# Prologue stages of a tile in four consecutive steps, one load of x, loads reordered, unit 0 six steps behind tile 0, bias product moved within the step

## What was changed

The eight prologue tiles of the first batch get the same schedule of stages as the later tiles: statistics in a tile's step 0, normalisation and transposition in its step 1, maximum, exponential and low part in step 2, compression weights and entries in step 3. Tile 0 begins six steps ahead of unit 0. The rows of x are loaded once: into `acc` for the first batch, into one of two `ini` buffers for the others; `xt` only holds normalised rows. Small per-tile buffers become double. The six weight chunks of the first group are loaded before the loop, two to a step, and the other loads are put in a new order. The cast and the quantisation of input2 come two steps later, the FFN products of the first eight tiles six. The product with the value bias (`blv_out`) and the transposition of the compressed keys stand in front of the scores in the step.

```diff
-AHEAD = 8
-FIRST, LAST = -9, NU + 5
+AHEAD = 6
+FIRST, LAST = -AHEAD, NU + 5
...
-LAGS = {"load": (-1, -1), "power": (0, 0), "stats": (1, 0), "norm": (1, 1), "turn": (1, 1), "hi": (1, 1),
-        "max": (2, 2), "ew": (1, 2), "lo": (2, 2), "wm": (2, 3), "et": (2, 3), "park": (0, 3)}
-
-BLOCK_LAGS = {"kv": (3, 4), "put": (2, 3), "rope": (4, 5), "turn": (5, 6), "hi": (4, 5), "lo": (5, 6)}
+LAGS = {"stats": 0, "power": 0, "norm": 1, "turn": 1, "hi": 1, "max": 2, "ew": 2, "lo": 2, "wm": 3, "et": 3,
+        "park": 3}
+
+BLOCK_LAGS = {"kv": 4, "put": 3, "rope": 4, "turn": 5, "hi": 4, "lo": 5}
...
-    return 4 + 7 * t if t < 8 else tile_base(t) + 2
+    return 10 + 7 * t if t < 8 else tile_base(t) + 2
...
-    out = []
-    for s in range(-8, NU):
+    out = [("w", 0, c, c // 2 - AHEAD) for c in range(6)]
+    for s in range(NU):
...
-        ini = sb("ini", [128, 512])
+        ini = sb("ini", [128, 2, 512])
...
+        def rows(t):
+
+            return acc[:, t, :] if t < 8 else ini[:, t % 2, :]
+
+        def rows_loaded(e, t):
+            if t < 8:
+                e.wait_ge(S["d_a%d" % t], 16)
+            else:
+                e.wait_ge(S["d_i%d" % (t % 2)], 16 * ((t - 8) // 2 + 3))
...
+            load_acc(0)
             e.dma_start(cst[:, :], consts).then_inc(S["d_c"], 16)
-            load_x(0)
-            e.dma_start(wcb[:, :], Wcmp.rearrange("n a -> a n").broadcast_to([128, 512])).then_inc(S["d_c"], 16)
-            e.dma_start(bcm[:, :], bc(bcmp, 1)).then_inc(S["d_c"], 16)
             e.dma_start(isc[:, 0:1], bc(sc0, 1)).then_inc(S["d_c"], 16)
             e.dma_start(isc[:, 1:2], bc(sc1, 1)).then_inc(S["d_c"], 16)
             load_chunk(0)
-            load_x(1)
...
+            e.dma_start(wcb[:, :], Wcmp.rearrange("n a -> a n").broadcast_to([128, 512])).then_inc(S["d_c"], 16)
+            e.dma_start(bcm[:, :], bc(bcmp, 1)).then_inc(S["d_c"], 16)
+            load_acc(1)
+            load_chunk(1)
+            load_acc(2)
+            load_acc(3)
             e.dma_start(wkv[:, :, 0:128], Wk.rearrange("(k p) n -> p k n", p=128)).then_inc(S["d_t"], 16)
             e.dma_start(wkv[:, :, 128:256], Wv.rearrange("(k p) n -> p k n", p=128)).then_inc(S["d_t"], 16)
...
+            load_chunk(2)
+            load_acc(4)
+            load_chunk(3)
+            e.dma_start(wrow[:, 0:128], bc(qnw, 128)).then_inc(S["d_t"], 16)
+            e.dma_start(wrow[:, 128:256], bc(knw, 128)).then_inc(S["d_t"], 16)
+            e.dma_start(tA[:, 1], tabs[0]).then_inc(S["d_t"], 16)
+            e.dma_start(tB[:, 1], tabs[1]).then_inc(S["d_t"], 16)
...
+            load_chunk(4)
+            load_acc(5)
+            load_chunk(5)
+            load_bias(0)
+            load_acc(6)
+            load_acc(7)
...
-                if -2 <= s < 2:
-                    load_w2(s + 2)
-                if -5 <= s < 3:
-                    load_acc(s + 5)
+                if 0 <= s < KT:
+                    load_w2(s)
...
+                if block_at(s, "turn") is not None:
+                    turn_ck(block_at(s, "turn"))
+                if 0 <= s < 64 and s % 8 == 5:
+                    blv_out(s // 8)
                 if u2 is not None:
                     scores(u2, 0)
                     scores(u2, 1)
                 if ffn_at(s, 3) is not None:
                     ffn(ffn_at(s, 3))
-                if block_at(s, "turn") is not None:
-                    turn_ck(block_at(s, "turn"))
...
                     out_proj(u4, 0)
                     out_proj(u4, 1)
-                if u4 is not None and u4 < 64 and u4 % 8 == 0:
-                    blv_out(u4 // 8)
...
-                if -1 <= s < 3:
-                    cast_w2(s + 1)
+                if 1 <= s <= KT:
+                    cast_w2(s - 1)
...
             def norm_stats(t):
-                xs = xt[:, t % XR, :]
-                e.wait_ge(S["d_x%d" % (t % XR)], 16 * (t // XR + 1))
-                if t >= 1:
-                    e.wait_ge(S["xn"], t)
-                e.bn_stats(st[:, 0:6], xs).then_inc(S["bs"], 1)
+                rows_loaded(e, t)
+                if t >= 2:
+                    e.wait_ge(S["xn"], t - 1)
+                e.bn_stats(st[:, t % 2, 0:6], rows(t)).then_inc(S["bs"], 1)
...
             def normalise(t):
                 xs = xt[:, t % XR, :]
                 e.wait_ge(S["rstd"], t + 1)
-                e.tensor_scalar(xs, xs, st[:, 6:7], st[:, 9:10], ALU.subtract, ALU.mult).then_inc(S["xn"], 1)
+                if t >= XR:
+                    e.wait_ge(S["et"], t - XR + 1)
+                e.tensor_scalar(xs, rows(t), st[:, t % 2, 6:7], st[:, t % 2, 9:10], ALU.subtract, ALU.mult).then_inc(S["xn"], 1)
...
+                if block_at(s, "lo") is not None:
+                    lo_ck(block_at(s, "lo"))
+                if 0 <= s < 64 and s % 8 == 5:
+                    bias_row(s // 8)
...
-                if u4 is not None and u4 < 64 and u4 % 8 == 0:
-                    bias_row(u4 // 8)
...
-                if 0 <= s < KT:
-                    excess(s)
-                    rejoin(s)
-                if s == -6:
+                if 2 <= s < 2 + KT:
+                    excess(s - 2)
+                    rejoin(s - 2)
+                if s == 2 - AHEAD:
                     tables()
```

More of the change, by code:

```diff
@@ L75, in tile_base @@
     return t - AHEAD if t < 8 else 64 * (t // 8 - 1) + 5 + 7 * (t % 8)
-LAGS = {"load": (-1, -1), "power": (0, 0), "stats": (1, 0), "norm": (1, 1), "turn": (1, 1), "hi": (1, 1),
-        "max": (2, 2), "ew": (1, 2), "lo": (2, 2), "wm": (2, 3), "et": (2, 3), "park": (0, 3)}
-BLOCK_LAGS = {"kv": (3, 4), "put": (2, 3), "rope": (4, 5), "turn": (5, 6), "hi": (4, 5), "lo": (5, 6)}
+LAGS = {"stats": 0, "power": 0, "norm": 1, "turn": 1, "hi": 1, "max": 2, "ew": 2, "lo": 2, "wm": 3, "et": 3,
+        "park": 3}
+BLOCK_LAGS = {"kv": 4, "put": 3, "rope": 4, "turn": 5, "hi": 4, "lo": 5}
 def tile_at(s, stage):
     for t in range(NTT):
-        if tile_base(t) + LAGS[stage][t >= 8] == s:
+        if tile_base(t) + LAGS[stage] == s:
             return t
@@ L93, in block_at @@
     for k in range(NTT // 4):
-        if tile_base(4 * k + 3) + BLOCK_LAGS[stage][k >= 2] == s:
+        if tile_base(4 * k + 3) + BLOCK_LAGS[stage] == s:
             return k
@@ L118, in weight_chunks @@
 def weight_chunks():
-    out = []
-    for s in range(-8, NU):
+    out = [("w", 0, c, c // 2 - AHEAD) for c in range(6)]
+    for s in range(NU):
         gi, i = s // 8, s % 8
-        if i == 3 and gi >= 0:
+        if i == 3:
             out += [("o", gi, 0, s), ("o", gi, 1, s)]
@@ L176, in build @@
         t2 = sb("t2", [128, 2, 2, 64])
-        tA = sb("tA", [128, NT, 2, 64])
-        tB = sb("tB", [128, NT, 2, 64])
+        tA = sb("tA", [128, 2, NT, 64])
+        tB = sb("tB", [128, 2, NT, 64])
         cA = sb("cA", [128, 2, 64])
@@ L192, in build @@
         q8 = sb("q8", [128, QR, 512], BF16)
-        a8 = sb("a8", [128, NT, 512], F8)
-        b8 = sb("b8", [128, NT, 512], F8)
+        a8 = sb("a8", [128, NT + 1, 512], F8)
+        b8 = sb("b8", [128, NT + 1, 512], F8)
         qa = sb("qa", [128, 512], BF16)
@@ L207, in build @@
         cst = sb("cst", [128, C_N])
-        a8w = sb("a8w", [128, 512], F8)
-        b8w = sb("b8w", [128, 512], F8)
         onef = sb("onef", [128, 128])
@@ L215, in build @@
         dg = sb("dg", [128, 128])
-        eg = sb("eg", [128, 128])
+        eg = sb("eg", [128, 2, 128])
         wm = sb("wm", [128, 32])
         sm = sb("sm", [128, 16])
-        st = sb("st", [128, 12])
+        smt = sb("smt", [128, 2, 12])
+        st = sb("st", [128, 2, 12])
         mh = sb("mh", [128, 4])
@@ L251, in f32, with slot8 @@
             return ap.bitcast(F32)
+        def rows(t):
[5 more added lines that the diff above has]
+                e.wait_ge(S["d_i%d" % (t % 2)], 16 * ((t - 8) // 2 + 3))
+        def slot8(t):
+            return min(t, NT)
         def bc(ap, n):
@@ L272, in run_sync @@
         def run_sync(e):
[L273 to L277, removed]
             def load_chunk(q):
@@ L321, in load_w2 @@
             def load_w2(kt):
-                if kt:
-                    e.wait_ge(S["c8"], kt)
-                e.dma_start(ini[:, :], W2[kt * 128:(kt + 1) * 128, :]).then_inc(S["d_2"], 16)
+                if kt >= 2:
+                    e.wait_ge(S["c8"], kt - 1)
+                e.dma_start(ini[:, kt % 2, :], W2[kt * 128:(kt + 1) * 128, :]).then_inc(S["d_i%d" % (kt % 2)], 16)
             def load_ini(t):
-                if t == 8:
+                if t < 10:
                     e.wait_ge(S["c8"], KT)
                 else:
-                    e.wait_ge(S["d_is"], 16 * (t - 8))
-                e.dma_start(ini[:, :], x[t // 8, (t % 8) * 128:(t % 8 + 1) * 128, :]).then_inc(S["d_i"], 16)
+                    e.wait_ge(S["d_is"], 16 * (t - 9))
+                e.dma_start(ini[:, t % 2, :], x[t // 8, (t % 8) * 128:(t % 8 + 1) * 128, :]).then_inc(
+                    S["d_i%d" % (t % 2)], 16)
```

(112 more changed lines are left out.)

## The program it belongs to

```python
x = L0_attn_hidden_states
xn = _layernorm(x, axis=-1)
x = x + attn(xn, ...) + ffn(xn, input2, scale, scale1)

# attn, in short
q  = apply_rope(rmsnorm(xn @ Wq + bq, qn_w), pos)
w_cmp = softmax((xn @ Wcmp + bcmp).reshape(B, C, 4))          # C = 256
entries = einsum('bcr,bcrh->bch', w_cmp, xn.reshape(B, C, 4, 512))
ck = apply_rope(rmsnorm(entries @ Wk + bk, kn_w), block_ends); cv = entries @ Wv + bv
ctx_sparse = top-8 softmax of mask(q @ ck.T * scale), times cv
lk = apply_rope(rmsnorm(xn @ Wlk + blk, kn_w), pos); lv = xn @ Wlv + blv
ctx_local = softmax of band_mask(q @ lk.T * scale) over the last 128 keys, times lv
attn = ((ctx_sparse + ctx_local) * 0.5) @ Wo + bo

# ffn: (xn * scale) and (input2 * scale1) rounded to float8_e4m3fn, then multiplied
```

## Where the time went without the edit

| what | value |
| --- | --- |
| median of 3 runs | 2682.16 us (2679.52 to 2686.39) |
| the profiled execution | 2679.63 us, span 2677.8 us |
| TensorE matmul busy | 2583.0 us (96% of the span) |
| VectorE busy | 2031.8 us (76%) |
| ScalarE busy | 1680.7 us (63%) |
| GpSimd busy | 1489.1 us (56%) |
| TensorE busy in the first two of 40 slices of the span, in tenths | 3, 6 |
| TensorE busy in each of the other 38 slices, in tenths | 9 (90% or more) |

### Profiler output for the unedited kernel

The page is one execution under the profiler, slowest core; times in us unless marked ns, Lnnn a source line. Parts: engine busy times, 40 slices in busy tenths (PEclk is TensorE's granted clock), DMA queues, the critical chain, the costliest instruction groups (busy, mean ns, idle before and its releaser), DMA issues. The chain is left out here.

```text
span 2677.8 us, 58382 instructions
## 1 busy us (share of the span) xinstructions
PE 2583.0 (96%) x16648; PEld 2311.9 (86%) x16648; DVE 2031.8 (76%) x7785; ACT 1680.7 (63%) x5845; POOL 1489.1 (56%) x2518
## 2 busy tenths in 40 slices
PE   3699999999999999999999999999999999999999
PEld 2588888888898888899988888889989999999998
DVE  5587778877778777888877777878777777777766
ACT  2465666666666666666666666666666666666665
POOL 2365555655567555556556656555556655555543
PEclk9799999999999999999999999999999999999999
DMA  4211110112232111111132111111113111111000
GB/s 108 71 37 48 56 48 30 51 48 60 68 99 72 48 53 52 52 46 47 52 114 93 48 45 47 50 52 54 51 51 124 57 32 34 36 33 33 29 17 33
DMA packets 158866, 145.97 MB, mean 55 GB/s; under 512 B 18898, under 2 KB 118740, under 8 KB 158548
## 3 DMA queue, kind: packets, MB, share of 16 engines
q1 hardware_dynamic: 158548, 142.24, 17.2%
HBM read 114.93 MB, written 27.26 MB: 53 GB/s over the span
## 5 line engine op out<-in xcount | busy, mean ns | idle before, releaser
L1186 POOL TENSOR_TENSOR t<-raw,tB 128x128 f32<-128x128 f32 x512 | 255.8, 519 | 653.5 <-DVE raw L808 653.2
L1156 POOL TENSOR_TENSOR r<-ss,mh 128x4 f32<-128x4 f32 x256 | 287.7, 1124 | 329.6 <-DVE ss L829 328.7
L440 PE MATMUL bQK<-wh,xh 128*128 128x512 f32 x1024 | 430.9, 421 | 0.0
L670 ACT ACTIVATE P<-P,nm,r 128x256 f32<-128x256 f32 (+1 forms) x512 | 300.9, 588 | 192.7 <-DVE nm L873 176.9
L442 PE MATMUL bQK<-wh,xl 128*128 128x512 f32 x1024 | 403.7, 394 | 0.0
L441 PE MATMUL bQK<-wl,xh 128*128 128x512 f32 x1024 | 403.4, 394 | 0.0
L664 ACT ACTIVATE raw<-raw,r 128x128 f32<-128x128 f32 x512 | 177.8, 395 | 354.1 <-POOL r L1156 294.9
L655 ACT ACTIVATE junk<-raw 128x128 bf16<-128x128 f32 x1024 | 305.7, 319 | 1.6 <-DVE raw L808 1.6
L458 PE MATMUL bVC<-wh,xl 128*128 128x256 f32 x1024 | 290.8, 284 | 0.0
L456 PE MATMUL bVC<-wh,xh 128*128 128x256 f32 x1024 | 290.4, 284 | 0.0
L457 PE MATMUL bVC<-wl,xh 128*128 128x256 f32 x1024 | 290.4, 284 | 0.0
(11 more groups left out here) (157 smaller groups left out, 7573.8 us busy)
## 6 DMA issues: line engine op xcount, KB each, us to landing
wr<-in_Wq SPq DMA_DIRECT2D x128, 128.0 KB, 2.4
wr<-in_Wlk SPq DMA_DIRECT2D x128, 128.0 KB, 2.8
wr<-in_Wlv SPq DMA_DIRECT2D x64, 256.0 KB, 3.1
wr<-in_Wo SPq DMA_DIRECT2D x64, 256.0 KB, 2.6
xt<-in_hidden_states SPq DMA_DIRECT2D x32, 256.0 KB, 3.1
out<-acc SPq DMA_DIRECT2D x32, 256.0 KB, 2.8
ini<-in_hidden_states SPq DMA_DIRECT2D x24, 256.0 KB, 3.3
xs<-xsh SPq DMA_DIRECT2D x24, 256.0 KB, 2.4
```

The source lines that it names most:

```text
L440: e.matmul(bQK[:, :], a, b, start=kt == 0, stop=False)
L670: e.activation(pl, pl, ACT.Exp, scale=r4[:, u % 4, 2 * h:2 * h + 1], bias=nm[:, u % 4, h, 1:2], accum_out=su[:, u % 4, h, 1:2]).then_inc(S ...
L1156: e.tensor_tensor(r4[:, u % 4], ss[:, u % 4], mh[:, 0:4], ALU.pow).then_inc(S["r4"], 1)
L1186: last = e.tensor_tensor(t2[:, :, :, d_], raw[:, u % 2, :, :, s_], tB[:, u % 8, :, d_].unsqueeze(1).broadcast_to([128, 2, 2, 32]), ALU.mult)
```

## Measured

The edit hardly moved the run time (-0.36%).

The median fell from 2681.61 us (6 runs, 2678.63 to 2686.39) to 2673.11 us (6 runs, 2669.68 to 2673.25): ratio of the means 0.9964, 95% interval 0.9951 to 0.9977. That is 8.5 us faster. The span of the profiled execution fell from 2677.8 to 2671.4 us, by 6.4 us.

The account below looks back on a forecast made before the run. The prediction took the start as bound by latency and TensorE as the limit from unit step 5. Its terms, -25 + 6 - 5 = -24 us, gave 2658 us, range 2644 to 2673.

Parts of the forecast that it names:

- TensorE is the limit once the units run: From unit step 5, at 138.8 us, TensorE hardly stops at full clock; only the latency-bound stretch ahead can be shortened.
- unit 0 would begin 25 us earlier: Prologue: six steps instead of eight precede unit 0, with tile stages overlapping; start near 47 us instead of 72.2, -25 us.
- GpSimd's gate: Front of the prologue: weight splits on GpSimd, each waiting for a transfer, hold the powers; third power put at 31 us.
- VectorE's own work: Prologue: with stages of four tiles overlapping in one step, VectorE's busy time sets the pace, about 6 us a tile.
- fuller steps: Steps 0 to 4 take in tiles 5 to 7, a few microseconds of VectorE each; 6 us given back.
- the bias product's move: Bias product no longer right behind the output product whose accumulation it awaited, 6.2 us in seven steps; counted as 5 gained.
- The way to no gain: Three front gates of 14 us each, fuller steps costing 10: unit 0 near 65 us, 2682 us; within 0.3% given 0.09.

## Afterwards

### Why the kernel gained 8.5 us and not 24

The forecast was 24 us. The change starts the units 20 us earlier and gives nearly all of it back in the first seven steps. The main cause is a new wait on VectorE. Normalised rows have two buffers, and a tile's entries, which read them, now stand two steps behind its normalisation; so the normalisation of a tile waits, in the same step, for the entries of the tile two before it. Those stand near the end of TensorE's step, behind projections and transpositions. VectorE stood still for 20.8 us in six such waits, 14.5 us of it (3.3, 6.4 and 4.8) in steps 0 to 2. With a third buffer alone the kernel took 2651.4 us, 31.6 us under the kernel before beside it, where the change alone gains 8.5.

The 17 us given back lie in two places. Steps 0 to 3 took 54.4 us, no more than before (54.0), but 37.0 with the third buffer: there the new wait hid a gain. Steps 4 to 6 took 48.6 us against 32.0 before, and still 47.9 with the third buffer: that loss is another one. Two smaller edits, told below, took about 8 us of it back, and the rest is open.

Point by point:

- That TensorE is the limit once the units run, and that only the time ahead of it can be won, was right from unit 7 on, where the changed kernel gains only 3.7 us more. With the bias product put back, the stretch from unit 7 to the end was 6.3 us longer, so the product's move accounts for this gain, and 2.6 us are lost again: between units 60 and 80 the lead over the kernel before falls from 9.9 to 7.3 us. Why was not tried.
- That unit 0 would begin 25 us earlier, near 47 us, was 5 us too much: it began at 52.5 us, 19.7 us earlier. GpSimd's gate was not the reason; the third power came at 26.5 us where 31 was forecast. The pace was: the forecast took VectorE's own work, about 6 us a tile, as the limit, but tiles came every 8.2 us, with 2.1 us of VectorE waiting for entries in each of three. With a third buffer, without that wait, they came every 7.3 us, and VectorE waited up to 2.9 us a tile for another TensorE product, a chain that the forecast left out too.
- That fuller steps would give back 6 us is the step that failed most. Steps 0 to 6 took 103.0 us (52.46 to 155.49) against 86.0 before (72.18 to 158.18): 17.0 us given back. The forecast counted the work moved into these steps and not the order in which one engine's list waits for another's. With the third buffer alone the same steps took 84.9 us, for two reasons that offset each other: steps 0 to 3 fell 17 us below the kernel before, which the forecast had not counted either, and steps 4 to 6 stayed 16 us above it.
- That the bias product's move saves 5 us was right in mechanism and near in size: TensorE's wait of 6.2 us for the accumulation vanished, and with the product put back the kernel gained 6.7 us less.
- The way to no gain that was named was three gates on GpSimd of 14 us each together with fuller steps that cost 10 us. The gates did not happen: the first three powers came at 13.9, 19.5 and 26.5 us. The fuller steps did, with 17 us, but the wait behind them was not named.

Why the loss shows late although the wait is early: before, steps 0 to 3 also took 54 us, but for another reason. TensorE stood 18.4 us for ScalarE's scaling of the keys, which stands in ScalarE's list behind a cast of input2 that waited, 18.3 us in three steps, for GpSimd's quantisation. In the changed kernel the casts come two steps later and wait only once, 0.6 us. TensorE's wait for the scaling is gone from these steps, and the new one on VectorE takes its place. That moving the casts freed TensorE is read from the two traces; it was not tried by itself. The evidence for the new wait is step 1: the projection of unit 1 ended on TensorE at 71.3 us, but VectorE, held in the normalisation until 74.1 us, picked it up at 75.9 us, and everything behind it was late. The Trainium skill says in "PSUM — Partial Sum Buffer", section "Engine vs sequencer instructions", that the queues of VectorE, ScalarE and GpSimd are "strict FIFO"; the trace agrees: with that product ready, VectorE stood idle for 2.8 of the 4.6 us and first ran the normalisation that stood ahead of it.

TensorE's clock makes up a good half of what the third buffer won back in steps 0 to 3. In the changed kernel TensorE rested 14.3 us there and its granted clock was 0.78 of full speed on average; with the third buffer it rested 6.1 us and the profile gives 1.00, though unit 0's first products still ran at the lower of its two levels. The same 184 matmuls were busy for 40.7 us in the one and 30.9 us in the other, so of the 18 us between the two stages 9.8 are matmuls that ran longer, at the lower clock, and 8.2 are rest.

Steps 5 and 6, in which the unit starts lose their lead over the kernel before (18.1 us at unit 5, 2.7 us at unit 7), have two smaller causes of the same kind. The rows of tile 8 wait for all four chunks of input2 to leave their buffers, though only three have to; loading them earlier moved unit 7 by 4.0 us. When the third buffer was there, it shortened steps 4 to 6 by 1.5 us (47.9 to 46.4) and the time by 1.9 us, within the uncertainty. And with six steps of lead the second block's compressed keys come just in time for unit 4: their low part stood on VectorE behind a quantisation, TensorE waited 4.9 us, and the clock fell behind it. Put ahead of the quantisation, with the two other edits, it brought 3.0 us more and shortened steps 4 to 6 from 46.4 to 39.7 us; that kernel, at 2645.5 us, is the fastest of those run. Even there steps 5 and 6 take 27.4 us against 19.4 before. Part of that is work that stood elsewhere before (the second block's keys and values, the first bias product); how much of it is a wait was not tried.

### What to carry to other kernels

When stages of one item are spread over more steps, count the buffers between writer and reader anew: a distance of two steps needs three buffers if the writer is not to wait for the reader inside the step. In a list that is worked in order, such a wait costs not only its own length but all that stands behind it, and its place matters as much as its length: 3 to 6 us in the steps where TensorE needed VectorE, 2 us where only the prologue ran. Work that is moved into steps with room is not cheap when it can wait for the end of another engine's step: here the first seven steps gave back 17 us where 6 were counted.

### What was not expected of the hardware

The price of TensorE's rests is paid twice in a stretch that is bound by latency. In the changed kernel the matmuls of 512 columns follow each other every 0.43 us at the lower of the two clock levels (1.2 GHz) after a rest of 4.05 us, as the first rows show, and every 0.23 us at the higher one (2.4 GHz), as the last ones show, within one step:

```profile
98.75 0.63 PE L454 MATMUL bQK<-wh,xl 128*128 128x512 f32 x1
99.18 0.63 PE L452 MATMUL bQK<-wh,xh 128*128 128x512 f32 x1
...
102.61 0.39 PE L453 MATMUL bQK<-wl,xh 128*128 128x512 f32 x1
102.84 0.40 PE L454 MATMUL bQK<-wh,xl 128*128 128x512 f32 x1
```

The Trainium skill, "TensorE: Matmul & The Clock Gate", section "Wait — 56ns, not 53.3ns?", gives 426.7 ns and 215.7 ns from start to start at 512 columns for the two levels; the first agrees with the trace's 0.43 us, the second is below its 0.23 us, and here the measured 0.23 us holds.
